# The order of equal keys in a counting sort: a constant preloaded into PSUM by TensorE, or a VectorE product with a mask

**Trace summary.** The page is one execution under the profiler, slowest core; times in us unless marked ns, Lnnn a source line. Parts: engine busy times, 40 slices in busy tenths (PEclk is TensorE's granted clock), DMA queues, the critical chain, the costliest instruction groups (busy, mean ns, idle before and its releaser), DMA issues. The chain is left out here.

```text
span 6433.2 us, 107427 instructions
## 1 busy us (share of the span) xinstructions
PE 4318.0 (67%) x26230; PEld 3500.6 (54%) x26230; DVE 4377.0 (68%) x14645; ACT 2599.4 (40%) x7277; POOL 4106.4 (64%) x5118
## 2 busy tenths in 40 slices
PE   7677777305555555865666666667777767899897
PEld 6566666304444444644555554256666755666665
DVE  8777777634444445885444447878888887777777
ACT  2455555213333334981000005744444445444443
POOL 0777777537777776546777771047777734777773
PEclk9888888755555556986776667888888877887877
DMA  2355555691111114723333330023333312222222
GB/s 68 108 149 153 147 152 152 108 56 51 54 54 54 54 54 113 197 72 80 79 79 80 80 79 15 6 68 79 82 81 81 83 43 66 74 74 74 73 74 54
DMA packets 833767, 530.86 MB, mean 83 GB/s; under 512 B 588741, under 2 KB 741145, under 8 KB 832794
## 3 DMA queue, kind: packets, MB, share of 16 engines
q1 hardware_dynamic: 673114, 234.30, 16.8%
q0 software_dynamic: 130112, 262.41, 13.9%
q10 hardware_dynamic: 29952, 27.28, 1.7%
HBM read 395.97 MB, written 127.69 MB: 81 GB/s over the span
## 5 line engine op out<-in xcount | busy, mean ns | idle before, releaser
L2275 POOL DMA_INDIRECT l2e_rows<-l_rows,columns x784 | 750.9, 958 | 579.9 <-POOLq L226 341.3
L1416 POOL DMA_INDIRECT spare<-l_rows,k_dst_of x784 | 742.1, 947 | 387.2 <-issue 237.8
L1272 POOL DMA_INDIRECT dst_rows<-l0d_out,l0d_idx x832 | 800.4, 962 | 282.4 <-issue 192.2
L1416 POOL DMA_INDIRECT table<-l_rows,k_dst_of x784 | 745.3, 951 | 306.5 <-issue 238.7
L853 POOL DMA_INDIRECT src_records<-sort_rec,sort_idx x784 | 768.6, 980 | 240.9 <-issue 230.3
L2291 PE MATMUL l2e_pV<-l2e_rows,ident 128*128 x1664 | 390.3, 321 | 284.4 <-SPq L2267 235.4
L1231 PE MATMUL l0d_pX<-table,l0d_ohT 128*128 x1664 | 459.5, 456 | 38.8 <-issue 9.5
L2291 PEld LDWEIGHTS l2e_pV<-l2e_rows,ident 128*128 128x128 f32 x1664 | 296.4, 223 | 321.3 <-issue 320.6
L1221 PE MATMUL l0d_pT<-identb,l0d_oh 128*128 128x128 bf16 x832 | 125.0, 304 | 504.7 <-DVE l0d_oh L1197 504.7
L1659 DVE TENSOR_TENSOR l1e_prod<-l1e_pG,table 128x512 f32<-128x512 f32 x196 | 135.5, 691 | 479.9 <-issue 466.2
L1231 PEld LDWEIGHTS l0d_pX<-table,l0d_ohT 128*128 128x128 f32 x1664 | 391.7, 325 | 92.0 <-issue 91.9
(11 more groups left out here) (423 smaller groups left out, 13327.3 us busy)
## 6 DMA issues: line engine op xcount, KB each, us to landing
l0m_rows<-dst_rows SPq DMA_DIRECT2D x196, 264.0 KB, 3.2
sort_rows<-lo_rows SPq DMA_DIRECT2D x196, 256.0 KB
sort_rec<-rec SPq DMA_DIRECT2D x98, 472.0 KB
l2e_lrow<-dst_local ACTq DMA_DIRECT2D x208, 128.0 KB
table<-src_records SPq DMA_DIRECT2D x196, 128.0 KB
table<-src_records SPq DMA_DIRECT2D x196, 100.0 KB
dst_rows<-l0d_out,l0d_idx POOLq DMA_INDIRECT x832
src_records<-sort_rec,sort_idx POOLq DMA_INDIRECT x784
```

The costliest lines, as they stand in the source:

```text
L1272: e.indirect_dma_start(kn.by_dst[:, :], bass.IndirectOffsetOnAxis(ap=r["idx"][:, st.quad, j:j + 1], axis=0), r["out"][:, st.quad, j, :], N ...
L1416: e.indirect_dma_start(r["rows"][:, i % ring, j, 0:width], None, table[:, :], bass.IndirectOffsetOnAxis(ap=columns[:, i * G + j:i * G + j ...
L2275: e.indirect_dma_start(r["rows"][:, i % RING, j, :], None, kn.l2_rows[:, :], bass.IndirectOffsetOnAxis(ap=kn.src_of[:, i * G + j:i * G + j ...
```

**Timings so far.**

| what | value |
|---|---|
| median of three runs | 6437.94 us |
| profiled execution, its own time | 6434.98 us |
| its span in the profile | 6433.2 us |
| first and last scatter of the sort (L853) | 234.1 us, 1240.3 us |
| busy from 600 to 800 us: TensorE, VectorE, ScalarE, GpSimd | 150.8, 156.6, 112.2, 152.5 us |
| granted TensorE clock from 600 to 800 us | 0.87 |

**Task.**

```python
edge_index = jnp.stack([src, dst])
...
row, col = (edge_index[0], edge_index[1])
alpha = s_i[row] + s_j[col] + b_att
alpha = jnp.where(alpha >= 0, alpha, 0.2 * alpha)
amax = jax.ops.segment_max(alpha, row, num_segments=n)
alpha = jnp.exp(alpha - amax[row])
asum = jax.ops.segment_sum(alpha, row, num_segments=n)
```

**Patch.** The constant `penh` goes, with the two matmuls that wrote it into the `same` bank. Each product in the bank now starts its own accumulation. After ScalarE has copied the products to `mask` (Relu now changes nothing, as they are 0 or 1), VectorE multiplies the eight masks in place by `beforeh`, which is 1 where the partition comes before the column, in one 128x1024 f16 operation, first in its round. `rank` waits for this product in place of ScalarE.

```diff
-    kn.beforeh, kn.penh, kn.identh, kn.onesh, kn.iotah = (
-        sb(n, [P, P], F16) for n in ("beforeh", "penh", "identh", "onesh", "iotah"))
+    kn.beforeh, kn.identh, kn.onesh, kn.iotah = (
+        sb(n, [P, P], F16) for n in ("beforeh", "identh", "onesh", "iotah"))
...
-            ch(e.tensor_scalar(kn.penh[:, :], kn.before[:, :], -1.0, None, ALU.add))
...
+            def strict(st):
+                wait_step(e, r["masked"], st)
+                mask = r["mask"][:, st.par, :, :]
+                e.tensor_tensor(mask, mask, kn.beforeh[:, None, :].to_broadcast([P, GT, P]), ALU.mult
+                                ).then_inc(r["strict"], 1)
+
...
-            run_steps(e, ch, [(bump, 2), (place, 3), (hot, 0), (finish, 3)], n, 0)
+            run_steps(e, ch, [(strict, 2), (bump, 2), (place, 3), (hot, 0), (finish, 3)], n, 0)
...
                 for h in range(2):
-                    e.matmul(r["same"][:, h, :, :], kn.identh[:, :], kn.penh[:, None, :].to_broadcast([P, 4, P]),
-                             start=True, stop=False, skip_group_check=True)
                     for j in range(4):
                         t = r["ohTs"][:, st.quad, (4 * h + j) * P:(4 * h + j + 1) * P]
-                        ins = e.matmul(r["same"][:, h, j, :], t, t, start=False, stop=(j == 3), skip_group_check=True)
+                        ins = e.matmul(r["same"][:, h, j, :], t, t, start=True, stop=True, skip_group_check=True)
                 ins.then_inc(r["same_done"], 1)
 
             def rank(st):
-                wait_step(e, r["masked"], st)
+                wait_step(e, r["strict"], st)
```

More of the change, by code:

```diff
@@ L868, in sort @@
                       ("prod", [P, GT, HEADS, NB], F32), ("idx", [P, 4, GT], I32), ("pos", [P, 2, GT], F32), ("upto", [P, 4, GT, NB], F32)],
-               sems=["cleared", "bumped", "hot", "low", "widened", "turned", "prefixed", "same_done", "masked", "ranked", "dranked",
+               sems=["cleared", "bumped", "hot", "low", "widened", "turned", "prefixed", "same_done", "masked", "strict", "ranked", "dranked",
                      "taken", "dtaken", "looked", "scored", "placed", "keyed"]
```

**Effect.** New time over old: 1.003, so close to no change.

With the change the kernel takes 6455.82 us, the median of 12 runs (6451.28 to 6465.87); the kernel before, on the same chips, 6438.67 us (12 runs, 6429.22 to 6440.74). The ratio is 1.003, with a 95% interval of 1.0022 to 1.0039: slower by 0.3%, about 17 us. The profiled execution of the change took 6462.46 us, its span is 6459.9 us. It is one of the slower runs, and the profiled one of before is one of the faster, so the two traces differ by more (27 us) than the medians do.

What follows compares the result with a forecast made beforehand. GpSimd's scatters were taken to pace the sort, where the change acts. On the time before, +2 us for a later pipeline fill and +3 us for slower GpSimd work gave 6443 us, range 6434 to 6458.

Steps and rivals of the forecast that it cites:

- no change: Whole kernel: the time stays within 0.2% of the kernel before; chance 0.75.
- slower by over 0.2%: Whole kernel: the change makes it slower by more than 0.2%; chance 0.20.
- two additions: In the sort: +2 us for a later pipeline fill, +3 us for GpSimd running slower beside more VectorE work.
- GpSimd sets the pace of the sort: In the sort: scatters of 0.959 us plus 0.3 us issue, 98 steps about 990 of 1,007 us.
- The two constant matmuls taken from TensorE buy nothing: Sort, each step: removing two TensorE matmuls of 0.38 us gains nothing, as TensorE isn't the pace.
- The product takes 0.7 to 1.3 us and VectorE has room for it: Sort, each step: the added VectorE product takes 0.7 to 1.3 us, within about 1.9 us of waiting.
- GpSimd may run a little slower beside more VectorE work: Sort scatters: up to 0.07 us a step longer beside the product, 7 us in all; +3 us taken.
- The pipeline fills 1.5 to 3 us later: Start of the sort: two products come before the first record is placed, 1.5 to 3 us; +2 taken.
- The strongest way to the other side: In the sort: upper-end fill and scatter costs, plus GpSimd waiting for later offsets in some steps, cost 20 us, giving 6458 us.

**Why the time came out slower when no change was the likeliest case.**

**The forecast and the result.** The forecast was 6443 us, with a range of 6434 to 6458. The measured 6455.82 us lies in the range, near its upper end, and the case that came, slower by over 0.2%, had been given a chance of 0.20. The range held partly by luck: its upper end was made of two additions at their upper ends and some waits of GpSimd. The waits never came, and both additions were larger than their upper ends.

**The main cause.** The change puts a VectorE product with two SBUF inputs into every step of a stage that GpSimd's scatters pace. (A scatter is an indirect DMA that GpSimd issues, 784 of them in the sort.) A scatter that begins after such an operation has begun waits for its end. The scatters became 16.3 us longer in all (784.9 instead of 768.6 us busy, mean 1001 instead of 980 ns, with the median unmoved at 0.96 us), and the first came 5.5 us later; that makes up the 22 us by which the sort ended later in the two profiled runs. The medians of the whole program differ by 17 us. Of the longer scatters, the product itself held up 24, for 6.5 us; the larger part, 8.2 us, came through the one-hot step, an operation of the same kind (a VectorE compare of 0.96 us with two SBUF inputs) that was already there: it had made 39 scatters long, and the product moved it so that it made 80 long. Two shorter compares, which read one SBUF tensor, hold up scatters too, and added 2.3 us. (The three parts make 17.0 us; the median, shorter by 1 ns, takes off 0.8.)

**Shown by runs.** The kernel before with a product of that shape added, which nothing read or waited for, was 18.5 us slower, with the same mean scatter, 1002 ns. Two kernels whose product took the same 1.22 us, one with an input in PSUM and one with both in SBUF, came to 24 and 60 us over the kernel before: of the scatters that began in the product, over 0.12 us before its end, none of 74 was lengthened in the first, and all 79, by 38.8 us, in the second. The 24 us of the first came mostly through the one-hots, which the longer product had moved: scatters lost 28.5 us at them instead of 10.9. The one-hot reading its numbers from PSUM, at the same length, made the kernel before 8.5 us faster, and brought the change from 17 us over it to level with it. The long scatters end 0.84 us after the VectorE operation, with a spread of 0.02 us, whether that operation is a one-hot or a product.

By the Trainium skill, page "SBUF — State Buffer", section "Who interferes with whom", a VectorE instruction with two SBUF inputs contends with a GpSimd instruction that reads SBUF, one with at most one SBUF input outside the two-port modes does not, and `tensor_scalar` can run in a two-port mode. By that rule the one-hot, the product and the compares can hold a scatter, and the operations on PSUM cannot; the counts agree (0 of 74, and 79 of 79). That the scatter is stopped where it reads its row numbers from SBUF is my inference.

**Step by step.**

- *GpSimd sets the pace of the sort.* Right. The issue gap before each scatter stayed 0.3 us, and in the sort every loss was in the scatters or before the first one.
- *The two constant matmuls taken from TensorE buy nothing.* Right as far as can be told: with them put back beside the product the kernel took 25 us more than the one before, and the sort was 1023.3 us from first to last scatter against 1022.7 in the change. (The change alone took 17 us more; the intervals of the two overlap.) TensorE's granted clock fell from 0.87 to 0.83 in the middle of the sort, and nothing followed from it there.
- *The product takes 0.7 to 1.3 us and VectorE has room for it.* Right: it takes 0.69 us, and VectorE still waited 145 us for the row loads in the sort, 177 before. Even with a product of 1.22 us that read PSUM VectorE still waited 101 us. The prediction spread the 177 us over about 95 steps; the row has 89 waits, so 2.0 us each, which changes nothing.
- *GpSimd may run a little slower beside more VectorE work, +3 us, 7 at most.* The mechanism was right and this term was mis-sized: it was 16.3 us. I took it from a single scatter that had been lengthened by 0.09 us beside the compares. The profile before had a better figure that I passed over: its mean scatter was 980 ns at a median of 959, so nearly 17 us were already being lost, 11 us of them at one-hots. The prediction's own sum had the same 17 us left over: 98 steps at the median made 990 of the 1,007 us. Two things were missing: the condition (two SBUF inputs, and a scatter that begins second), and that an inserted operation also moves those behind it.
- *The pipeline fills 1.5 to 3 us later, +2.* Too small: the first scatter came 5.5 us later. 1.1 us of that was there before the sort's scatters began (the last scatter of the stage ahead began at 231.9 instead of 230.8 us). The rest is GpSimd's wait for the first records, 6.7 us instead of 2.3. The prediction had the mask ready some 4 us before VectorE's round. That is so in the middle of the sort (4.3 us is the median in the trace before), but for the first two steps the mask came 3.2 and 4.5 us after the round had begun; without the product nothing on VectorE waited for it. Now in its third round VectorE waits 3.5 us for ScalarE's mask, and only then gives TensorE its offsets; TensorE waits 5.8 us instead of 2.8, and from 216 to 232 us it was granted a clock of 0.51 instead of 0.79, so that its rank matmuls take 0.64 instead of 0.40 us. With the product that nothing waits for, the first scatter was at 234.5 us, against 234.1, and the clock in that stretch 0.76; with the product waited for and the constant matmuls put back, it was at 240.7 us and the clock 0.50, so the lighter load of TensorE is not what lowered it.
- *The strongest way to the other side: the two additions at their upper ends and some steps in which GpSimd waits, +20 us.* The size was close, and the two additions were the cause, but beyond their upper ends (16.3 us against 7, and 5.5 against 3); after the first scatter GpSimd's waits stayed as long as the issue gap.

These are the waits of the fill in the kernel after: VectorE's product, then TensorE's prefix, a rank matmul, and the first scatter (start us, length us, idle before it).

```profile
222.00 0.69 DVE L706 TENSOR_TENSOR sort_mask<-sort_mask,beforeh 128x1024 f16<-128x1024 f16 x1 [3.51 <-ACT sort_mask L774]
...
223.31 1.63 PE L790 MATMUL sort_prefix<-sort_ohhi,sort_ohlo 128*128 128x392 f16 x8 [5.83 <-DVE sort_upto L698]
...
226.07 0.64 PE L813 MATMUL sort_rank<-sort_upto,sort_ohTf 128*128 128x49 f32 x2
...
239.63 0.96 POOL L856 DMA_INDIRECT src_records<-sort_rec,sort_idx  x1 [6.73 <-DVEq L751]
```

**Left open.** How many scatters a moved one-hot holds up depends on where it falls among them. That is set by the arrival of the row loads and by everything VectorE does from there to the one-hot, and I have no rule that foretells it. It may also change from run to run: the change's 12 runs spread over 15 us and those of the kernel before over 12, and one trace per kernel does not show how the counts vary. Open too is whether the 4.9 us in a GpSimd wait long after the sort (346.2 instead of 341.3 us) belong to the change.

**What to carry to other kernels.**

Where GpSimd's indirect DMAs set the pace, an operation on an idle-looking VectorE has a price that depends on where its inputs lie: with two in SBUF, each scatter that begins inside it waits for its end; with one of the two in PSUM it holds up none. One SBUF input is not always safe: the `tensor_scalar` compares of this kernel have one and held up scatters for 4.8 us before and 7.1 us after. Compare the mean of the scatters with their median, and sum the difference by what VectorE ran at their beginning: that is the size of the term, before and after. And when an operation is inserted, look for operations of that kind behind it in the same round, since moving them can cost more than the new one does.

**What the runs showed of the hardware that was not expected.**

- A scatter of 0.96 us reached 1.9 us when it began inside a product of 1.22 us with two SBUF inputs. All 79 that began after the product did, and over 0.12 us before its end, were lengthened, and ended 0.83 us after it. The 17 that began up to 0.04 us ahead of it were not.
- At a near tie of a scatter and an operation with two SBUF inputs, one of them keeps its length and the other waits. In the kernel whose product reads PSUM two scatters each began 0.02 us after a one-hot; the first kept its length and the one-hot took 1.03 us, the second took 1.77 us and the one-hot 0.97:

```profile
677.28 1.03 DVE L376 TENSOR_TENSOR sort_ohhi<-khh,iotah 128x784 f16<-128x784 f16 x1
677.30 0.95 POOL L855 DMA_INDIRECT src_records<-sort_rec,sort_idx  x1 [0.30 <-issue]
...
687.56 0.97 DVE L376 TENSOR_TENSOR sort_ohhi<-khh,iotah 128x784 f16<-128x784 f16 x1
687.58 1.77 POOL L855 DMA_INDIRECT src_records<-sort_rec,sort_idx  x1 [0.30 <-issue]
```

  In the kernel before, 21 one-hots that a scatter followed by at most 0.020 us took 1.01 to 1.03 us instead of 0.96, and the scatters stayed at 0.96; the three scatters that followed by 0.021 us took 1.77 us. So the scatter costs VectorE at most 0.06 us here, and VectorE costs the scatter up to the whole operation.
- The compares hold a scatter at a second point. Of the scatters in the kernel after, 14 that had begun 0.4 to 0.7 us ahead of a compare ended 0.12 us after it, 1.9 us in all. The 4 scatters that were long under a one-hot reading PSUM are of this kind, as here (278.46 + 1.03 = 279.49, and 278.89 + 0.48 = 279.37):

```profile
278.46 1.03 POOL L861 DMA_INDIRECT src_records<-sort_rec,sort_idx  x1 [0.31 <-issue]
278.89 0.48 DVE L715 TENSOR_SCALAR sort_ohTs<-sort_rows,pcol 128x1024 f16<-128x1024 f16 x1
```

- A product need not be all 16-bit for this: the one with an f32 constant (1.22 us) held scatters up for 38.8 us, the all-16-bit one (0.69 us) for 6.5 us.
- The same page of the Trainium skill, "SBUF — State Buffer", in the same section reports that a `tensor_tensor` was not seen to stall a DMA, and infers that this is because generating descriptors needs the write interface. For the indirect DMAs of this kernel the measurement differs: they were held up by `tensor_tensor` operations with two SBUF inputs.
